# A graph layer with a mixture of experts: VectorE's edge loop with 12 chunks in its body, a smaller bias load, 12 last gathers and no drain of Pool

## The chip, the cores and the metric

The kernel runs on one core of a Trainium2 chip. The core has TensorE (PE in the profile, its weight loads PEld), VectorE (DVE), ScalarE (ACT), Pool (POOL) and SyncE (SP), each with an instruction stream of its own, and 16 DMA engines that serve the queues of all of them. The metric is the device time of one launch in microseconds (us), as the median of several runs.

## The reference, cut to what matters

There are 12,500 nodes with 256 features and 200,000 edges with 128 features, sorted by destination. First comes one attention layer over the edges, then a feed-forward layer of 8 experts, each node going to one.

```
h = layernorm(x) @ Wn.T + bn;  e = edge_attr @ We.T + be
a = leaky_relu(sum((h[src] + e) * attn))             # one score per edge
a = exp(a - segment_max(a, dst)[dst]);  a = a / (segment_sum(a, dst)[dst] + 1e-16)
x = x + relu(segment_sum(h[src] * a, dst))
h = layernorm(x);  p = softmax(h @ gate_w + gate_b);  idx = argmax(p)
pos = rank of the node among those of its expert;  kept = pos < C
x = x + (relu(h @ w1[idx] + b1[idx]) @ w2[idx] + b2[idx]) * p[idx] * kept
```

## The kernel before

The program is written engine by engine, with semaphores between them, in four blocks. At a block's end every engine drains and meets the others at a barrier; the instructions of a block's end bear the number of the block's first line (L95, L552, L1068, L1385).

**Prepare** normalises the nodes and writes a table `node_rows`: 256 features and one score column per node.

**Edges** goes through 104 chunks of 16 steps. A step is a tile of up to 128 edges that go to one tile of 128 nodes; there are 1660 steps, so that the last chunk has 12 real ones and 4 of padding. For each step Pool gathers the 128 source rows (L619, `gathered`, three buffers, 16 gathers per chunk). It may gather for a chunk when TensorE has summed that step of three chunks before. VectorE has the most kinds of work: for chunk c it reads 32 table entries into registers (L885 to L887), rescales the open node tile (L867, the "factor instruction", the first big one of a chunk), adds the 16 step sums from PSUM into `node_sums` (L870), and between them, ahead of time, works on the next chunk's scores (L742, then L755, the "raw score", which adds the gathered score column to the edges' own part) and on the dot products of the edge features two chunks on (L718; 98 of the 104 chunks have such). ScalarE builds a one-hot matrix per step with the softmax weight in it, and TensorE multiplies it with the gathered rows (L1019). The raw score of chunk c + 1 stands among the steps of chunk c, about 12 us ahead of chunk c + 1's factor instruction, since the segment maximum, the exponentials and the rescale factor come between.

The function `in_threes` lays out each engine's chunks: a loop whose body is three chunks (the buffers come in threes), with straight code ahead of it and behind it. VectorE's main loop goes over chunks 3 to 92; chunk 93 on is straight, and from chunk 96 on it has no dot products. Each engine has such a loop of its own.

At the end of the edge stage SyncE loads what the next stage needs: `gate_x_first`, `gate_w` (as 256 pieces of 32 bytes) and `gate_b`, the 8 gate biases, which it spreads over 128 partitions and 14 places (1792 pieces of 32 bytes). They go through SyncE's queue to the same 16 DMA engines as the gathers.

**Route** normalises the nodes again in 15 batches, takes the gate's logits, gives each node a slot in its expert's list, and lets Pool scatter the rows into `expert_rows` (L1368, 98 scatters). The running count of each expert goes from batch to batch in a small tile `carry`.

**Experts** loads slot rows, turns them with TensorE (L1497), splits each factor into a high and a low part for three products (L1524 and L1540), and Pool scatters the rows to the output (L1753).

Of the kernel before, what the change touches and what calls it, by code (L numbers as in the profile page):

```python
# [26 lines left out]
ALU = mybir.AluOpType  # L27
# [12 lines left out]
def ceil_div(a, b):  # L40
    return -(-a // b)


class Sizes:


    def __init__(self, x, src, edge_attr, w1):
        self.nodes, self.dim = x.shape
        self.edges = src.shape[1]
        self.edge_dim = edge_attr.shape[1]  # L50
        self.experts, _, self.hidden = w1.shape
# [8 lines left out]
        assert self.last_edges < P and self.chunks > self.dot_chunks > 6  # L60
        self.step_blocks = ceil_div(self.chunks * CHUNK_STEPS, P)
# [21 lines left out]
def prepare(nc, z, x, src, dst, Wn, bn, We, be, attn, T, D):  # L83
# [11 lines left out]
    with ExitStack() as ctx:  # L95
# [57 lines left out]
        block = ctx.enter_context(nc.Block())  # L153
# [371 lines left out]
def in_threes(engine, start, end, group):  # L525


    numbered = lambda a, b: [(c % 3, c // 3, c) for c in range(a, b)]
    a, b = min(end, 3 * ceil_div(start, 3)), max(start, 3 * (end // 3))
    if start < a:  # L530
        group(numbered(start, a))
    if b - a > 3:
        with engine.Fori(a // 3, b // 3) as n:
            group([(i, n, 3 * n + i) for i in range(3)])
    elif a < b:
        group(numbered(a, b))
    if max(a, b) < end:
        group(numbered(max(a, b), end))


def edges(nc, z, edge_attr, x, gate_w, gate_b, T, D, acc):
# [10 lines left out]
    with ExitStack() as ctx:  # L552
# [51 lines left out]
        block = ctx.enter_context(nc.Block())  # L604

        @block.gpsimd
        def _(pool):
            def group(chunks):
                for i, n, c in chunks:
                    of = lambda g: T["first_src"][:, c * G + g:c * G + g + 1] if early(c, 3) else idx[i][:, g:g + 1]  # L610
                    if not early(c, 3):
                        pool.wait_ge(idx_loaded[i], 16 * n)
                    for g in range(G):
                        if g % 4 == 0:
                            if not early(c, 3):

                                pool.wait_ge(step_summed, (c - 3) * G + g + 4)
                            pool.sem_inc(z.passed, 1)
                        pool.indirect_dma_start(rows[i][:, g, 0:W], None, D["table"][:, :],  # L619
                                                bass.IndirectOffsetOnAxis(of(g), 0)).then_inc(gathered[i], 16)  # L620

            in_threes(pool, 0, 3, group)
            in_threes(pool, 3, C, group)

        @block.sync
        def _(sp):
# [72 lines left out]
            sp.dma_start(T["gate_b"][:], gate_b.rearrange("(a b e) -> a b e", a=1, b=1).to_broadcast([P, 2 * z.turn, z.experts]))\  # L699
# [5 lines left out]
        def _(v):  # L705
# [22 lines left out]
            def score_steps(i, n, c, columns, ahead):  # L728
# [19 lines left out]
                def raw_scores():  # L748
                    if ahead:
                        keep_dots(ahead[2])  # L750
                    v.wait_ge(gathered[i], 16 * G * (n + 1))
# [3 lines left out]
                    nc.vector.tensor_tensor(raw[:], rows[i][:, :, W - 1], aligned[:], ALU.add).then_inc(raw_ready, 1)  # L755
# [152 lines left out]
            in_threes(v, 3, DC - 3, group)  # L908
# [69 lines left out]
        def _(pe):  # L978
# [35 lines left out]
            def tile(i, c, g):  # L1014
# [4 lines left out]
                nc.tensor.matmul(sums[g % RING][:, 0:S], onehot[:, g % RING, :], rows[i][:, g, 0:S],  # L1019
# [35 lines left out]
def route(nc, z, x, gate_w, gate_b, w1, b1, w2, b2, T, D, acc, out, F):  # L1055
# [12 lines left out]
    with ExitStack() as ctx:  # L1068
# [20 lines left out]
        carry = sb("carry", [P, E])  # L1089
# [15 lines left out]
        block = ctx.enter_context(nc.Block())  # L1105
# [94 lines left out]
        def _(v):  # L1200
# [28 lines left out]
            def choose(b):  # L1229
# [11 lines left out]
                nc.vector.tensor_tensor(lg, lg, gb[:, 0:k, :], ALU.add).then_inc(lg_ready, 1)  # L1241
# [9 lines left out]
                nc.vector.tensor_copy(hot[:, :, 0], carry[:])  # L1251
# [5 lines left out]
                link(nc.vector.tensor_copy(carry[:], cum[:, :, k]))  # L1257
# [28 lines left out]
            link(nc.vector.memset(carry[:], 0.0))  # L1286
# [88 lines left out]
def experts(nc, z, w1, b1, w2, b2, T, D, out, F):  # L1375
# [6 lines left out]
    HR, RAW, M, R = 4, 3, 2, z.slot_row  # L1382
    WEIGHT, MEAN, RSTD, ID = range(z.dim, R)
    turns = E // 2
    with ExitStack() as ctx:  # L1385
# [30 lines left out]
        block = ctx.enter_context(nc.Block())  # L1416
# [72 lines left out]
        def _(pe):  # L1489
# [55 lines left out]

            turn_rows(0, 0, 0, True)
# [215 lines left out]
def gnn_moe(nc, x, src, dst, edge_attr, Wn, bn, We, be, attn, gate_w, gate_b, w1, b1, w2, b2, out):  # L1762
    z = Sizes(x, src, edge_attr, w1)
    with ExitStack() as ctx:
# [24 lines left out]
        with ExitStack() as sums:  # L1789
            with ExitStack() as gnn:  # L1790
# [12 lines left out]
                    "gate_b": right("gate_bias", [P, 2 * z.turn, z.experts]),  # L1803
# [31 lines left out]
```

## Time and profile before

| | us |
|---|---|
| median of 3 runs | 3239.71 (3236.94 to 3240.38) |
| profiled execution | 3239.16 |
| its span in the trace | 3237.4 |
| edge stage, first gather to last VectorE step | 168 to 2296 |
| route | 2297 to 2466 |
| experts | 2466 to 3237 |
| busy in the span: PE, DVE, ACT, POOL | 2529.6, 2112.1, 1912.2, 1912.8 |

No engine is busy all the time over the span, as the three stages have different limits. The rows below are those of single stretches. In all of them times count from the span's start, and "idle before" an instruction is the time in which its engine showed no work, put down to what released it; "issue" is time for which the profile shows no other engine's or DMA's event.

### The profile page before, as it was taken

Reading aid. Unit: us, or ns where it says so; the run is one execution under the profiler, and the core shown is the slowest. Engines: PE = TensorE matmul, PEld = TensorE weight load, DVE = VectorE, ACT = ScalarE, POOL = GpSimd, SP = SyncE. Lnnn points to the kernel's source line nnn. Section 1 sums busy time; section 2 is a strip of 40 time slices with the busy share of each in tenths; the row PEclk is TensorE's granted clock in tenths of the full one; section 3 lists DMA queues with packets and bytes.
Section 4 is the critical chain, followed back from the end, with each engine's and each line's share of the span. In section 5 each row is a group of like instructions: output and inputs, shape, how many; then the busy total and the mean of one; then the engine's idle time right before and its main releaser. Section 6 shows DMA issues by size and latency. Waiting matters only on the chain. (4 is left out here: it accounts for less than half of the span.)

```text
span 3237.4 us, 56761 instructions
## 1 busy us (share of the span) xinstructions
PE 2529.6 (78%) x9025; PEld 1725.8 (53%) x9025; DVE 2112.1 (65%) x9709; ACT 1912.2 (59%) x4950; POOL 1912.8 (59%) x1951
## 2 busy tenths in 40 slices
PE   6937777777777777777777677775895999999997
PEld 5724444434344434434444343442684888888886
DVE  6766666666666666666666666674794666666665
ACT  3646566566666566566566566675883555555554
POOL 4077777777777777777777777777272222222222
PEclk8967666677766677677666767777656999999999
DMA  6666666566666666666555555544484212222210
GB/s 196 198 191 172 171 171 171 162 181 171 171 168 171 168 171 171 172 171 175 150 158 158 157 158 159 159 123 119 144 270 115 61 49 52 71 59 69 73 32 15
DMA packets 439742, 459.05 MB, mean 142 GB/s; under 512 B 88524, under 2 KB 370179, under 8 KB 439487
## 3 DMA queue, kind: packets, MB, share of 16 engines
q0 software_dynamic: 109776, 244.14, 27.8%
q1 hardware_dynamic: 302731, 186.22, 20.2%
q10 hardware_dynamic: 26980, 26.23, 2.6%
q14 instruction: 209, 1.71, 0.2%
q8 instruction: 46, 0.75, 0.1%
HBM read 388.31 MB, written 76.38 MB: 144 GB/s over the span
## 5 line engine op out<-in xcount | busy, mean ns | idle before, releaser
L619 POOL DMA_INDIRECT gathered<-node_rows,chunk_src x1616 | 1546.7, 957 | 492.3 <-issue 440.8
L1019 PE MATMUL sums<-gathered,onehot 128*128 128x257 f32 x3328 | 1439.0, 563 | 455.7 <-DVE node_sums L870 205.3
L1019 PEld LDWEIGHTS sums<-gathered,onehot 128*128 128x128 f32 x3328 | 779.4, 268 | 930.4 <-issue 397.1
L949 ACT ACTIVATE onehot<-dist,prob,neg_prob 128x128 f32<-128x128 f32 x1664 | 805.8, 484 | 508.2 <-PE sums L1019 501.6
L870 DVE TENSOR_TENSOR node_sums<-sums,node_sums 128x257 f32 x1560 | 648.7, 416 | 71.1 <-DVE node_sums L870 33.9
L938 ACT ACTIVATE dist<-iota,neg_pos 128x128 f32<-128x128 f32 x1664 | 643.8, 387 | 8.2 <-issue 8.1
L1753 POOL DMA_INDIRECT out<-slot_out,slot_rows x128 | 182.7, 1428 | 595.8 <-DVE slot_out L1683 363.9
L718 DVE CUSTOM_DVE_ANT_0 edge_rows<-edge_rows,we_attn 128x128 f32<-128x128 f32 x1568 | 433.2, 281 | 6.6 <-DMA edge_rows<-in_edge_attr 6.6
L1630 DVE TENSOR_TENSOR h_low<-h_raw,h_high 128x492 fp32r<-128x492 f32 x256 | 169.9, 669 | 262.6 <-ACT h_high L1592 262.4
L867 DVE SCALAR_TENSOR_TENSOR node_sums<-node_sums,factor,sums 128x257 f32 x104 | 50.2, 483 | 414.4 <-PE sums L1019 231.0
L1589 ACT ACTIVATE h_raw<-exp_psH,b1s 128x492 f32<-128x492 f32 x256 | 174.0, 680 | 102.5 <-PE exp_psH L1524 92.7
L742 DVE COPY aligned_dots<-dots 128x1 f32 x1664 | 233.2, 145 | 0.2
L1524 PE MATMUL exp_psH<-x_high,w_high 128*128 128x492 f32 x512 | 200.1, 391 | 5.2 <-issue 3.2
L1540 PE MATMUL exp_psY<-h_high,w_high 128*128 128x492 f32 x512 | 199.9, 390 | 0.0
L1524 PE MATMUL exp_psH<-x_high,w_low 128*128 128x492 f32 x512 | 198.0, 387 | 0.0
L1524 PE MATMUL exp_psH<-x_low,w_high 128*128 128x492 f32 x512 | 197.9, 387 | 0.0
L1540 PE MATMUL exp_psY<-h_high,w_low 128*128 128x492 f32 x512 | 197.1, 385 | 0.0
L1540 PE MATMUL exp_psY<-h_low,w_high 128*128 128x492 f32 x512 | 197.0, 385 | 0.0
L920 ACT ACTIVATE expd<-centred 16x128 f32<-16x128 f32 x104 | 32.1, 308 | 271.1 <-DVE centred L840 271.1
L1592 ACT ACTIVATE h_high<-exp_psH,b1s 128x492 fp32r<-128x492 f32 x256 | 173.5, 678 | 0.0
L1558 ACT ACTIVATE slot_yT<-exp_psY,b2s 128x492 f32<-128x492 f32 x64 | 42.9, 672 | 187.2 <-PE exp_psY L1540 187.2
L1368 POOL DMA_INDIRECT expert_rows<-slot_row,slot_of x98 | 99.3, 1013 | 56.5 <-issue 25.3
(230 smaller groups left out, 3132.3 us busy)
## 6 DMA issues: line engine op xcount, KB each, us to landing
edge_rows<-in_edge_attr SPq DMA_DIRECT2D x195, 512.0 KB
gathered<-node_rows,chunk_src POOLq DMA_INDIRECT x1616
w_raw<-in_L_ffn_w SPq DMA_DIRECT2D x16, 1024.0 KB, 9.4
expert_rows<-zeros SPq DMA_DIRECT2D x64, 249.8 KB
slot_rows<-expert_rows SPq DMA_DIRECT2D x31, 499.7 KB
node_rows<-node_row ACTq DMA_DIRECT2D x13, 903.0 KB, 7.9
node_x<-in_x ACTq DMA_DIRECT2D x13, 896.0 KB, 7.0
out<-slot_row SPq DMA_DIRECT2D x13, 896.0 KB, 5.2
```

What stands on the lines that cost most here:

```text
L619: pool.indirect_dma_start(rows[i][:, g, 0:W], None, D["table"][:, :], bass.IndirectOffsetOnAxis(of(g), 0)).then_inc(gathered[i], 16)
L718: op = nc.vector.tensor_tensor_reduce(out=ea[r][:, g % H, :], in0=ea[r][:, g % H, :], in1=T["we"][:], scale=1.0, scalar=0.0, op0=ALU.mult, ...
L742: op = nc.vector.tensor_copy(aligned[:, g:g + 1], dots[:, ds(columns[g], 1)])
L870: nc.vector.tensor_tensor(at, sums[g % RING][:, 0:S], at, ALU.add).then_inc(step_added, 1)
L938: nc.scalar.activation(dist[:, g % RING, :], T["iota"][:], ACT.Abs, bias=T["neg_pos"][:, ds(c * G + g, 1)])\
L949: nc.scalar.activation(onehot[:, g % RING, :], dist[:, g % RING, :], ACT.Relu, scale=neg_prob[i][:, g:g + 1], bias=prob[i][:, g:g + 1]).th ...
L1019: nc.tensor.matmul(sums[g % RING][:, 0:S], onehot[:, g % RING, :], rows[i][:, g, 0:S], start=True, stop=True).then_inc(step_summed, 1)
L1524: op = nc.tensor.matmul(psH[f % HR][:, 0:z.block], w[:, k, f * P:(f + 1) * P].bitcast(F32R), xT[:, k, :].bitcast(F32R), start=(k == 0 and ...
L1540: op = nc.tensor.matmul(psY[n][:, 0:z.block], w[:, k, n * P:(n + 1) * P].bitcast(F32R), h[:, k, :].bitcast(F32R), start=(k == 0 and part = ...
L1589: nc.scalar.activation(h_raw[:, f % RAW, :], psH[f % HR][:, 0:z.block], ACT.Relu, bias=b1s[i][:, f:f + 1])\
L1592: nc.scalar.activation(h_high[:, f, :].bitcast(F32R), psH[f % HR][:, 0:z.block], ACT.Relu, bias=b1s[i][:, f:f + 1]).then_inc(relu_ready, 1)
L1753: pool.indirect_dma_start(out[:, :], bass.IndirectOffsetOnAxis(xs[b][:, t, ID:ID + 1].bitcast(I32), 0), total[b % 2][:, t, :], None, bound ...
```

## The change

It has six parts.

1. VectorE's main loop is laid out with 12 chunks in its body (`in_threes` with k = 4). The loop now goes over chunks 12 to 83, in 6 passes; 3 to 11 and 84 to 94 are straight code.
2. `gate_b` is loaded as 8 values per partition, not 14 times 8, and the addition to the logits repeats it.
3. Pool gathers 12 times for the last chunk. Its raw score is made in two instructions (128x12, and 128x4 with the twelfth column repeated), and TensorE's last four steps read the twelfth step's rows.
4. All four blocks end without the drain of Pool's sequencer.
5. Route's `carry` tile goes; the next batch copies the count from the previous batch's sums.
6. In the experts block TensorE multiplies 20 times into PSUM tiles, with no use made of the results, ahead of the first turned rows.

```diff
-def in_threes(engine, start, end, group):
+def in_threes(engine, start, end, group, k=1):
...
-    a, b = min(end, 3 * ceil_div(start, 3)), max(start, 3 * (end // 3))
+    a, b = min(end, 3 * k * ceil_div(start, 3 * k)), max(start, 3 * k * (end // (3 * k)))
...
-        with engine.Fori(a // 3, b // 3) as n:
-            group([(i, n, 3 * n + i) for i in range(3)])
+        with engine.Fori(a // (3 * k), b // (3 * k)) as n:
+            group([(i % 3, n * k + i // 3, 3 * k * n + i) for i in range(3 * k)])
...
-        block = ctx.enter_context(nc.Block())
+        block = ctx.enter_context(nc.Block(no_gpsimd_drain=True))
...
+                    real = z.steps - c * G if isinstance(c, int) and c == C - 1 else G
...
-                    for g in range(G):
+                    for g in range(real):
...
-            sp.dma_start(T["gate_b"][:], gate_b.rearrange("(a b e) -> a b e", a=1, b=1).to_broadcast([P, 2 * z.turn, z.experts]))\
+            sp.dma_start(T["gate_b"][:], gate_b.rearrange("(a e) -> a e", a=1).to_broadcast([P, z.experts]))\
...
-                    v.wait_ge(gathered[i], 16 * G * (n + 1))
+                    v.wait_ge(gathered[i], 16 * G * n + 16 * real)
...
-                    nc.vector.tensor_tensor(raw[:], rows[i][:, :, W - 1], aligned[:], ALU.add).then_inc(raw_ready, 1)
+                    op = nc.vector.tensor_tensor(raw[:, 0:real], rows[i][:, 0:real, W - 1], aligned[:, 0:real], ALU.add)
...
-            in_threes(v, 3, DC - 3, group)
+            in_threes(v, 3, DC - 3, group, 4)
...
+                at = min(g, z.steps - c * G - 1) if isinstance(c, int) and c == C - 1 else g
...
-                nc.vector.tensor_copy(hot[:, :, 0], carry[:])
+                if b > 0:
+                    before = sizes[b - 1]
+                    nc.vector.tensor_copy(hot[:, :, 0], hots(before)[1][:, :, before])
...
-                link(nc.vector.tensor_copy(carry[:], cum[:, :, k]))
...
+            for n in range(WARM):
+                nc.tensor.matmul(psH[n % HR][:, 0:z.block], F["w1_high"][:, 0, 0:P].bitcast(F32R),
+                                 F["w1_low"][:, 0, 0:z.block].bitcast(F32R), start=True, stop=True)
             turn_rows(0, 0, 0, True)
```

VectorE's stream, at the end of its main loop's body and behind it, before the change. L533 is the loop's own; the rows behind the branch are the first of chunk 93, L718 and L742 a dot product and the alignment of its result.

```order
L870 TENSOR_TENSOR node_sums<-sums,node_sums 128x257
L854 ISA
L854 SCALAR_TENSOR_TENSOR factor<-open_node,rescale,other_node 128x1
L533 REGISTER_ALU
L533 COMPARE_AND_BRANCH
L885 TENSOR_LOAD chunk_offsets
L886 ISA x2
L887 ISA x2
L867 ISA
L867 SCALAR_TENSOR_TENSOR node_sums<-node_sums,factor,sums 128x257
```

The same place after it; here the rows behind the branch are those of chunk 84.

```order
L878 TENSOR_TENSOR node_sums<-sums,node_sums 128x257
L862 ISA
L862 SCALAR_TENSOR_TENSOR factor<-open_node,rescale,other_node 128x1
L534 REGISTER_ALU
L534 COMPARE_AND_BRANCH
L893 TENSOR_LOAD chunk_offsets
L894 ISA x2
L895 ISA x2
L875 ISA
L875 SCALAR_TENSOR_TENSOR node_sums<-node_sums,factor,sums 128x257
```

The rows of a chunk read alike; what moved is the branch. The body had 412 rows of this listing and has 1630, and the whole stream of VectorE had 3124 and has 6379.

Pool's stream at the end of the edge stage, before.

```order
L619 DMA gathered<-node_rows,chunk_src 128x258 x4
L533 REGISTER_ALU
L533 COMPARE_AND_BRANCH
L619 DMA gathered<-node_rows,chunk_src 128x258 x32
L552 UNCONDITIONAL_BRANCH
L1357 UNCONDITIONAL_BRANCH
L1363 IOTA slot_row 128x7
```

And after.

```order
L621 DMA gathered<-node_rows,chunk_src 128x258 x4
L534 REGISTER_ALU
L534 COMPARE_AND_BRANCH
L621 DMA gathered<-node_rows,chunk_src 128x258 x28
L553 UNCONDITIONAL_BRANCH
L1366 UNCONDITIONAL_BRANCH
L1372 IOTA slot_row 128x7
```

Pool's loop is as it was, and the two straight chunks behind it have 28 gathers rather than 32.

TensorE's stream where route ends and the experts begin, before.

```order
L1333 MATMUL route_ps<-hot_sums,all_ones 128x24
L1068 UNCONDITIONAL_BRANCH
L1488 UNCONDITIONAL_BRANCH
L1497 MATMUL exp_psT<-ident,slot_xn 128x123 x8
L1524 MATMUL exp_psH<-x_high,w_high 128x492
```

And after; `w_low` and `w_high` are the split weights of the first expert.

```order
L1342 MATMUL route_ps<-hot_sums,all_ones 128x24
L1077 UNCONDITIONAL_BRANCH
L1497 UNCONDITIONAL_BRANCH
L1556 MATMUL exp_psH<-w_low,w_high 128x492 x20
L1506 MATMUL exp_psT<-ident,slot_xn 128x123 x8
L1533 MATMUL exp_psH<-x_high,w_high 128x492
```

Twenty matmuls of 492 columns stand ahead of the eight transposes.

## Rows read from the trace of the kernel before

**Rows 1.** What engines waited for: engine, line <- releaser: total us, times, longest us.

```profile
POOL gathered L619 <- issue: 454.8, 1493, 0.3
...
DVE node_sums L867 <- PE sums L1019: 231.0, 75, 3.6
...
DVE node_sums L867 <- issue: 183.4, 29, 6.7
...
DVE raw_score L755 <- DMA gathered<-node_rows,chunk_src: 33.3, 5, 22.4
```

**Rows 2.** Timeline of Pool: start us, us, line, operation, tiles [idle before <- releaser].

```profile
249.34 0.97 POOL L619 DMA_INDIRECT gathered<-node_rows,chunk_src  x1 [0.30 <-PE sums L1019]
...
2206.98 0.95 POOL L619 DMA_INDIRECT gathered<-node_rows,chunk_src  x1 [0.30 <-issue]
...
2248.25 0.95 POOL L619 DMA_INDIRECT gathered<-node_rows,chunk_src  x1 [0.30 <-issue]
...
2267.03 0.94 POOL L619 DMA_INDIRECT gathered<-node_rows,chunk_src  x1 [0.30 <-issue]
```

**Rows 3.** Timeline of VectorE, factor instruction of three successive chunks, over a back edge.

```profile
977.58 0.48 DVE L867 SCALAR_TENSOR_TENSOR node_sums<-node_sums,factor,sums 128x257 f32 x1 [3.08 <-PE sums L1019]
...
1000.70 0.48 DVE L867 SCALAR_TENSOR_TENSOR node_sums<-node_sums,factor,sums 128x257 f32 x1 [6.35 <-issue]
...
1020.16 0.48 DVE L867 SCALAR_TENSOR_TENSOR node_sums<-node_sums,factor,sums 128x257 f32 x1 [3.12 <-PE sums L1019]
```

**Rows 4.** Timeline of VectorE, an early raw score and a factor instruction in straight code.

```profile
234.68 0.18 DVE L755 TENSOR_TENSOR raw_score<-gathered,aligned_dots 128x16 f32<-128x16 f32 x1 [5.14 <-DMA gathered<-node_rows,first_src]
...
2118.77 0.48 DVE L867 SCALAR_TENSOR_TENSOR node_sums<-node_sums,factor,sums 128x257 f32 x1 [2.91 <-PE sums L1019]
```

**Rows 5.** Timeline of VectorE, raw scores and factor instructions of the last chunks.

```profile
2209.83 0.18 DVE L755 TENSOR_TENSOR raw_score<-gathered,aligned_dots 128x16 f32<-128x16 f32 x1 [6.39 <-DMA gathered<-node_rows,chunk_src]
...
2247.75 0.18 DVE L755 TENSOR_TENSOR raw_score<-gathered,aligned_dots 128x16 f32<-128x16 f32 x1 [22.37 <-DMA gathered<-node_rows,chunk_src]
...
2259.71 0.48 DVE L867 SCALAR_TENSOR_TENSOR node_sums<-node_sums,factor,sums 128x257 f32 x1 [2.90 <-PE sums L1019]
...
2263.13 0.17 DVE L755 TENSOR_TENSOR raw_score<-gathered,aligned_dots 128x16 f32<-128x16 f32 x1
...
2277.19 0.17 DVE L755 TENSOR_TENSOR raw_score<-gathered,aligned_dots 128x16 f32<-128x16 f32 x1
```

**Rows 6.** DMA issues in 2220 to 2250 us: queue, count, KB, us to landing.

```profile
gate_bias<-in_L_ffn_gate_b SPq DMA_DIRECT2D x1, 56.0 KB, 21.1
...
gate_weights<-in_L_ffn_gate_w SPq DMA_DIRECT2D x1, 8.0 KB, 5.0
```

**Rows 7.** Stretches: us, busy (x) of PE, PEld, DVE, ACT, POOL; PEclk, DMA share, GB/s.

```profile
2232.00:2236.00 4.00, 0.00 (x0) 0.00 (x0) 0.00 (x0) 0.00 (x0) 3.08 (x4) 0.50 0.05 5
2455.00:2466.00 11.00, 0.00 (x0) 0.00 (x0) 0.00 (x0) 0.00 (x0) 0.97 (x1) 0.50 0.04 14
```

**Rows 8.** Instructions of line 1068 (end of route): duration ns min/median/max, first and last start.

```profile
L1068 POOLq DRAIN  x1: 8060/8060/8060, 2457.9 to 2457.9; - x1
```

**Rows 9.** Timeline of Pool, start of the route stage.

```profile
2296.93 0.14 POOL L1363 IOTA slot_row<- 128x7 int32 x1 [28.96 <-POOLq L552]
...
2317.03 1.04 POOL L1368 DMA_INDIRECT expert_rows<-slot_row,slot_of  x1 [19.96 <-DVE slot_of L1273]
```

**Rows 10.** Chain of waits in 2440 to 2500 us: start us, us, what.

```profile
2471.88 1.92 PE exp_psT L1497 x8
...
2473.82 0.67 DVE x_high L1612
...
2475.79 12.81 PE exp_psH L1524 x48
2488.60 0.84 PE exp_psT L1497 x8
2489.45 10.72 PE exp_psY L1540 x48
```

More of the change, by code:

```diff
@@ L60, in __init__ @@
         assert self.last_edges < P and self.chunks > self.dot_chunks > 6
+        assert 0 < self.steps - (self.chunks - 1) * CHUNK_STEPS <= CHUNK_STEPS
         self.step_blocks = ceil_div(self.chunks * CHUNK_STEPS, P)
@@ L603, in edges @@
         no_max = sb("no_max", [1, 1])
-        block = ctx.enter_context(nc.Block())
+        block = ctx.enter_context(nc.Block(no_gpsimd_drain=True))
         @block.gpsimd
@@ L750, in raw_scores @@
                         keep_dots(ahead[2])
-                    v.wait_ge(gathered[i], 16 * G * (n + 1))
+                    ends_here = isinstance(c, int) and c == C - 1
+                    real = z.steps - c * G if ends_here else G
+                    v.wait_ge(gathered[i], 16 * G * n + 16 * real)
                     v.wait_ge(aligned_ready, c + 1)
@@ L754, in raw_scores @@
                         v.wait_ge(score_ready, c)
-                    nc.vector.tensor_tensor(raw[:], rows[i][:, :, W - 1], aligned[:], ALU.add).then_inc(raw_ready, 1)
+                    op = nc.vector.tensor_tensor(raw[:, 0:real], rows[i][:, 0:real, W - 1], aligned[:, 0:real], ALU.add)
+                    if real < G:
+                        op = nc.vector.tensor_tensor(raw[:, real:G], rows[i][:, real - 1:real, W - 1].to_broadcast([P, G - real]),
+                                                     aligned[:, real:G], ALU.add)
+                    op.then_inc(raw_ready, 1)
                 def scores():
@@ L1018, in tile @@
                     pe.wait_ge(step_added, c * G + g - RING + 1)
-                nc.tensor.matmul(sums[g % RING][:, 0:S], onehot[:, g % RING, :], rows[i][:, g, 0:S],
+                at = min(g, z.steps - c * G - 1) if isinstance(c, int) and c == C - 1 else g
+                nc.tensor.matmul(sums[g % RING][:, 0:S], onehot[:, g % RING, :], rows[i][:, at, 0:S],
                                  start=True, stop=True).then_inc(step_summed, 1)
@@ L1088, in route @@
         hot_all, cum_all = (sb(n, [P, E * (2 * U + 1)], BF16) for n in ("hot", "hot_sums"))
-        carry = sb("carry", [P, E])
         picked, place, over, slot_f = sb("picked", [P, E, 2 * U]), sb("place", [P, 2 * U]), sb("over", [P, 2 * U]), sb("slot_f", [P, 2 * U])
@@ L1104, in route @@
         chain = sem("route_chain")
-        block = ctx.enter_context(nc.Block())
+        block = ctx.enter_context(nc.Block(no_gpsimd_drain=True))
         end = lambda b: firsts[b] + sizes[b]
@@ L1240, in choose @@
                                              wide(row[:, 0:k, RSTD]), ALU.mult))
-                nc.vector.tensor_tensor(lg, lg, gb[:, 0:k, :], ALU.add).then_inc(lg_ready, 1)
+                nc.vector.tensor_tensor(lg, lg, gb[:].unsqueeze(1).to_broadcast([P, k, E]), ALU.add).then_inc(lg_ready, 1)
                 v.wait_ge(lg_ready, b + 1)
@@ L1285, in _ @@
                 nc.vector.memset(share[:, :, e:e + 1], e / E)
-            link(nc.vector.memset(carry[:], 0.0))
+            link(nc.vector.memset(hots(sizes[0])[0][:, :, 0], 0.0))
             v.wait_ge(w_summed, 1)
@@ L1381, in experts @@
     E, NB, K1, K2, TB, PR = z.experts, z.blocks, z.k1, z.k2, 4, z.slot_tile
-    HR, RAW, M, R = 4, 3, 2, z.slot_row
+    HR, RAW, M, R, WARM = 4, 3, 2, z.slot_row, 20
     WEIGHT, MEAN, RSTD, ID = range(z.dim, R)
@@ L1415, in experts @@
             sem("y_turned"), sem("y_scaled"))
-        block = ctx.enter_context(nc.Block())
+        block = ctx.enter_context(nc.Block(no_gpsimd_drain=True))
         def number(m, i, b):
@@ L1802, in gnn_moe @@
                     "gate_w": right("gate_weights", [P, z.k1, z.experts]),
-                    "gate_b": right("gate_bias", [P, 2 * z.turn, z.experts]),
+                    "gate_b": right("gate_bias", [P, z.experts]),
                 }
```

2 lines of the change are left out of this document (1 added, 1 removed).

## The prediction

> **What bounds the kernel now.** Read the waits first. Of the edge stage's gathers on Pool, 1493 started after an idle time put down to "issue", the longest of them 0.3 us; VectorE's factor instruction (the first of each chunk) waits 231.0 us in 75 chunks for TensorE and 183.4 us in 29 chunks for issue; and its raw score waits for gathered rows only 5 times, 33.3 us in all, 22.4 of it once [rows 1]. So VectorE has long holes, and Pool has none.
>
> Pool's timeline says the same as a clock. Its gathers come as 0.95 us of work and 0.30 idle, one after the other, from chunk 4 (249.34) to chunk 103 (2248.25): 1998.91 us for 99 chunks, 20.19 each, and the last one ends at 2267.03 + 0.94 = 2267.97 [rows 2]. VectorE's own period, factor to factor, is 1020.16 - 1000.70 = 19.46 us inside the loop's body, and 1000.70 - 977.58 = 23.12 over a back edge [rows 3]. With one back edge in three chunks that is (23.12 + 2 x 19.46) / 3 = 20.68, just above Pool's 20.19: VectorE falls behind by half a microsecond per chunk. Its buffers (three chunks deep) swallow that. At the start it is the one that waits, 5.14 us at 234.68 [rows 4], and at chunk 100 it waits for rows again, 6.39 us at 2209.83 [rows 5], because the chunks after the last dot products are shorter for it. Pool's stream therefore sets when the edge stage can end, from its first chunk to its last, and VectorE's lag is gone before the end.
>
> Then come two serial places. Chunk 101's raw score waits 22.37 us, to 2247.75 [rows 5], although Pool issued the last gather of that chunk long before (chunk 100 ended at 2206.98 + 0.95 = 2207.93 and its score began 1.90 later; chunk 101 follows 20 us on) [rows 2, 5]. What lies there is the gate's bias load, 21.1 us to landing [rows 6]; in 2232 to 2236 the DMA engines move 5 GB/s, though Pool issues on [rows 7]. And between route and experts no engine works from 2456 on: Pool's sequencer drains for 8.06 us from 2457.9 [rows 8].
>
> **The change part by part.**
>
> *The loop body of 12.* Body chunks 3 to 92 had 29 back edges; 12 to 83 in bodies of 12 have 5, and the rest is straight code. Price of a back edge: 183.4 / 29 = 6.32 against 231.0 / 75 = 3.08 [rows 1], so 3.24 us, and 24 x 3.24 = 78 us of VectorE's time. All of it lies beside Pool's stream, which doesn't slow for VectorE and won't speed up for it. VectorE goes from half a microsecond slower than Pool to 0.5 faster, and waits for rows instead. I take 0. What covers the gain is Pool's 20.19; with Pool faster, it would be up to 78.
>
> A rule speaks against this step. What the rows show: straight code beyond the loop has a hole of 2.91 us at 2118.77, no longer than in the body [rows 3, 4]. The Trainium skill, "Advanced Engine Details and Errata", section "ISA Cache", says that an engine holds 32 KB of instructions in two lines of 256; VectorE's new body has 1630 rows and could not stay there, so that every pass is fetched anew. What that could cost here is the slower rival below.
>
> *The small bias load and the 12 last gathers.* They only work together. Without the load's 1792 pieces of 32 bytes (now 128), chunk 101's rows land 1.90 us after Pool, as chunk 100's did: 2207.93 + 16 x 1.252 + 1.9 = 2229.9 (1.252 from the 15 steps between the two last rows of [rows 2]). The other loads stay; gate_w took 5.0 us [rows 6], with 256 such pieces. At the old rate, 1792 in 21.1 us, the 384 pieces left make at most 4.5 us, so 2234.4 at the latest. From a raw score to its factor is 2259.71 - 2247.75 = 11.96, and on to the next raw score 2263.13 - 2259.71 = 3.42 [rows 5]. VectorE then is ready for chunk 102's at 2245.3 to 2249.8, and that chunk's rows land at 2247.95 + 1.9 = 2249.8: no delay is left even at the late end. The last chunk's twelfth gather ends at 2248.25 + 11 x 1.252 + 0.95 = 2262.97 [rows 2], so its rows are there at 2264.9; VectorE is ready at 2249.8 + 11.96 + 3.42 = 2265.2 by its longest step and a little earlier by its other. The last raw score moves from 2277.19 [rows 5] to about 2264.9: **-12.3**, with -12.0 for the slower step. From there to the route's first instruction at 2296.93 [rows 9] is VectorE's and TensorE's own work, unchanged. The load alone would give 2247.94 + 20.03 (the last of 16 gathers ends at 2267.97) + 1.9 = 2269.9, so 7.3; the 12 gathers alone 0, as chunk 101 would still start the chain at 2247.75. The extra raw-score instruction (128 x 4) costs at most another 0.17 [rows 5], and is inside the rounding.
>
> *No drain of Pool.* Four drains go. Those of prepare and edges end long before the last engine does: Pool's first route instruction waited 28.96 us for the others at 2296.93 [rows 9]. Nothing from these. Route's is on the path: 2457.9 + 8.06 = 2466.0 [rows 8], and the first transpose of the experts follows by way of one load at 2471.88 [rows 10]. Pool's last scatter had ended, no engine ran from 2455 to 2466 but Pool with 0.97 us [rows 7]. I take the whole length, **-8.1**, bounds 0 and -8.1. At the kernel's end there is one more; its price isn't in a row that I lean on, and I put it at **-0.5** as an estimate, between nothing and a microsecond.
>
> *Route.* The `carry` copy goes from each of 15 batches; Pool's scatters set that stage's pace, and it shows in the first batch alone, where Pool waits 19.96 us for slots [rows 9]. One small copy is about as long as the raw score, 0.17 us [rows 5]: **-0.2**.
>
> *Twenty matmuls ahead of the first transposes.* The few words on the change don't name them. TensorE had a granted clock of 0.50 while it idled before [rows 7], 1.2 of 2.4 GHz. Its first 8 transposes took 1.92 us and the first 48 matmuls 12.81; the next ones 0.84 and 10.72 [rows 10]. So at most 1.1 + 2.1 = 3.2 us are to be had, and the 2.09 are on the path only if the clock holds through the 2 us in which VectorE splits x between the transposes' end at 2473.80 and 2475.79 [rows 10]. Against it, 20 cold matmuls take 20 x 12.81 / 48 = 5.3 us by the mean of that first row, and more if all run at the lower level (twice 10.72 / 48 each, 8.9 us). They can start at the barrier, which lies 2471.88 - 2466.0 = 5.9 us ahead of the transposes, so the worst is 3.0 late. Between -3.2 and +3.0 I take **-1.0**: a warm start for the transposes, little for the rest.
>
> Sum: -12.3 - 8.1 - 0.5 - 0.2 - 1.0 = **-22.1 us**, against the profiled execution's 3239.16 (span 3237.4), which is 0.55 below the median of the runs, 3239.71: 3217.1, and I say **3217**.
>
> **The rivals.**
>
> *The drain's time stays.* The wait is for something that the barrier or the next load would wait for too (the change doesn't do there what it says). For it: no row shows what the 8.06 us are spent on. Against: every engine had stopped, and nothing was moving but the 14 GB/s of 2455 to 2466 [rows 7]. Time: 3217 + 8 = 3225.
>
> *The bias load isn't what holds chunk 101.* Then the stage ends where it did: 3217 + 12 = 3229. For it: the rows show the two only at the same time. Against it: 5 GB/s in the very stretch, and a landing of 21.1 us beside a wait of 22.37 [rows 5 to 7].
> By the Trainium skill, "DMA: Bandwidth & Descriptors", section "Queues, rings and completion order", a DMA engine takes turns between queues packet by packet, so that gathers would be slowed and not stopped, and the time would tend to this rival; the 22.37 us wait doesn't agree with a mere slowing.
>
> *VectorE is the bound after all.* If Pool's steady 20.19 were VectorE's pace handed back through the buffers, the 78 us would come off: 3217 - 78 = 3139. Against it: a Pool that waits shows it, and its idle times never pass 0.3 us [rows 1]; and at 234.68, with VectorE waiting for it, Pool had the same pace [rows 2, 4].
>
> *Slower: long code starves VectorE.* If the instructions of the long body and the straight stretches come late once a chunk, at the back edge's price of 3.24 us, VectorE needs 19.46 + 3.24 = 22.7 against Pool's 20.19, and 2.5 x 92 chunks = 230 us come on top: 3447. It decides as soon as the late fetch costs over 20.19 - 19.46 = 0.73 us per chunk. Against it is the straight code's hole of 2.91 us [rows 4].
>
> **How the numbers follow.** Forecast 0.80 (its own range 3212 to 3222: -2.2 to +4.0 for the clock around what I took, half a microsecond for the end, the rest for single runs); drain stays 0.08; bias load innocent 0.03; these two together, 3237, 0.03; VectorE the bound 0.03; starved 0.03. Range 3211 to 3228: it takes in the forecast and the rival of the drain, and leaves out 0.12 and a little of the forecast's tails. A measurement of this kernel can tell about 0.2%, 6.5 us, from no change. Faster by more are the forecast, either of the two stays alone and VectorE the bound, 0.94; within 0.2% both together, 0.03; slower the starved one, 0.03.
>
> **What would show it.** Right: Pool's gathers still at 0.30 us idle and 20.19 us per chunk, four fewer in all; VectorE's raw scores waiting for gathered rows all along (some 0.7 us in most chunks); no wait near 22 us at chunk 101; route's first instruction at about 2284.6; no drain after the last scatter, and the first transposes about 20 us earlier than 2471.88. Wrong: Pool's period moving with VectorE's; holes of some 6 us ahead of the factor instruction in straight code; a new idle stretch after the last scatter; transposes later than the slot rows' landing.

## The result and the profile after

The changed kernel takes 3209.69 us (median of 5 runs, 3206.98 to 3211.14), the kernel before 3236.94 (5 runs): a ratio of 0.991 with a 95% interval of 0.9896 to 0.9924, so 27.25 us less. The prediction said 3217 and a range down to 3211: right in direction, 7.3 us too high, and 1.3 below its range. The profiled execution took 3209.76 us, its span is 3208.0; before it was 3237.4.

The waits of the changed kernel, in the form of [rows 1] (engine, line <- releaser: total us, times, longest us); L621 was L619, L875 was L867, L759 was L755.

```profile
POOL gathered L621 <- issue: 467.6, 1535, 0.3
...
DVE node_sums L875 <- PE sums L1028: 297.2, 98, 3.3
...
DVE raw_score L759 <- DMA gathered<-node_rows,chunk_src: 138.9, 78, 5.7
...
DVE node_sums L875 <- issue: 35.3, 6, 6.6
```

Pool still never waits longer than 0.3 us. VectorE's waits for issue are 6 rather than 29, and what it gains there it now waits for gathered rows: 78 times, 138.9 us. The time of the back edges (the branches from a loop's end to its head) is not on the path; it changed its name.

Pool's timeline at the points of [rows 2] and at the route's start, and VectorE's last raw scores as in [rows 5].

```profile
248.27 0.95 POOL L621 DMA_INDIRECT gathered<-node_rows,chunk_src  x1 [0.30 <-issue]
...
2245.56 0.94 POOL L621 DMA_INDIRECT gathered<-node_rows,chunk_src  x1 [0.30 <-issue]
...
2259.28 0.94 POOL L621 DMA_INDIRECT gathered<-node_rows,chunk_src  x1 [0.30 <-issue]
...
2281.92 0.15 POOL L1372 IOTA slot_row<- 128x7 int32 x1 [21.70 <-POOLq L553]
...
2438.78 0.98 POOL L1377 DMA_INDIRECT expert_rows<-slot_row,slot_of  x1 [0.30 <-issue]
```

```profile
2227.90 0.18 DVE L759 TENSOR_TENSOR raw_score<-gathered,aligned_dots 128x16 f32<-128x16 f32 x1 [5.70 <-DMA gathered<-node_rows,chunk_src]
...
2262.58 0.17 DVE L759 TENSOR_TENSOR raw_score<-gathered,aligned_dots 128x12 f32<-128x12 f32 x1 [0.31 <-DMA gathered<-node_rows,chunk_src]
2262.67 0.15 DVE L761 TENSOR_TENSOR raw_score<-gathered,aligned_dots 128x4 f32<-128x4 f32 x1
```

Chunk 101's score waits 5.70 us, not 22.37. The last gather ends at 2259.28 + 0.94 = 2260.22, and the last score follows 2.4 us later.

The chain of waits where the experts begin, as in [rows 10] (start us, us, what).

```profile
2441.73 7.34 PE exp_psH L1556 x20
2449.07 0.44 PE exp_psT L1506 x4
...
2452.07 10.90 PE exp_psH L1533 x48
2462.97 0.84 PE exp_psT L1506 x8
2463.81 10.72 PE exp_psY L1549 x48
```

The drain is gone. The last scatter begins at 2438.78, and the experts' first instruction follows 2.9 us later; before it was 11.0.

Cut at the same events in both traces, the 29.4 us between the two spans lie here:

| stretch | before, us | after, us | change | predicted |
|---|---|---|---|---|
| launch to chunk 4's first gather | 249.34 | 248.27 | -1.1 | 0 |
| from there to chunk 103's first gather | 1998.91 | 1997.29 | -1.6 | 0 |
| from there to route's first instruction | 48.68 | 36.36 | -12.3 | -12.3 |
| from there to Pool's last scatter | 158.32 | 156.86 | -1.5 | -0.2 |
| from there to the experts' first instruction | 10.99 | 2.91 | -8.1 | -8.1 |
| from there to the first product with w2 (exp_psY) | 23.0 | 21.9 | -1.1 | -1.0 |
| from there to the end of TensorE's last product | 732.3 | 729.2 | -3.1 | 0 |
| from there to the end | 15.9 | 15.2 | -0.7 | -0.5 |

Four of the sum's five terms came in near their price, one of them, the matmuls', by two errors that cancel. What was missed lies in four stretches that were taken to stay as they were, or nearly: the first two, route's from its first instruction to the last scatter, and the experts' from the first product with w2 on.

The row of -3.1 is one event. TensorE's timeline of the kernel before, at the back edge of its loop over the experts:

```profile
2846.38 0.39 PE L1540 MATMUL exp_psY<-h_low,w_high 128*128 128x492 f32 x1
2846.60 0.39 PE L1540 MATMUL exp_psY<-h_high,w_low 128*128 128x492 f32 x1
2850.21 0.49 PE L1524 MATMUL exp_psH<-x_high,w_high 128*128 128x492 f32 x1 [3.22 <-issue]
2850.53 0.38 PE L1524 MATMUL exp_psH<-x_low,w_high 128*128 128x492 f32 x1
```

The same place in the changed kernel:

```profile
2820.86 0.39 PE L1549 MATMUL exp_psY<-h_low,w_high 128*128 128x492 f32 x1
2821.09 0.39 PE L1549 MATMUL exp_psY<-h_high,w_low 128*128 128x492 f32 x1
2821.38 0.48 PE L1533 MATMUL exp_psH<-x_high,w_high 128*128 128x492 f32 x1
2821.70 0.38 PE L1533 MATMUL exp_psH<-x_low,w_high 128*128 128x492 f32 x1
```

A hole of 3.22 us "for issue" stands behind the back edge before, and not after ("issue" is time for which the profile shows no other engine's or DMA's event). Everywhere else in that stage the two traces keep within 0.2 us of each other.

### The profile page after: what moved, and what is told of

Read it like the earlier page. It is cut to its first block and busy times, and to the rows that moved or that the text cites. A ratio compares the mean times of both kernels' runs of the same rounds, so it can differ in the third digit from the quotient of the medians.

```text
span 3208.0 us, 56559 instructions
## 1 busy us (share of the span) xinstructions
PE 2513.0 (78%) x9045; PEld 1691.1 (53%) x9045; DVE 2115.6 (66%) x9694; ACT 1908.0 (59%) x4950; POOL 1905.8 (59%) x1947
## 5 line engine op out<-in xcount | busy, mean ns | idle before, releaser
L621 POOL DMA_INDIRECT gathered<-node_rows,chunk_src x1612 | 1541.4, 956 | 491.0 <-issue 453.6
L1028 PE MATMUL sums<-gathered,onehot 128*128 128x257 f32 x3328 | 1396.4, 546 | 432.1 <-DVE node_sums L878 216.9
L1028 PEld LDWEIGHTS sums<-gathered,onehot 128*128 128x128 f32 x3328 | 747.4, 258 | 886.6 <-ACT onehot L957 408.9
L878 DVE TENSOR_TENSOR node_sums<-sums,node_sums 128x257 f32 x1560 | 647.3, 415 | 64.6 <-DVE node_sums L878 28.9
L875 DVE SCALAR_TENSOR_TENSOR node_sums<-node_sums,factor,sums 128x257 f32 x104 | 50.1, 482 | 332.5 <-PE sums L1028 297.2
L991 PE MATMUL psA<-ident,score 128*16 128x128 f32 x104 | 39.9, 383 | 132.8 <-DVE score L769 132.3
```

The costliest lines, as they stand in the source:

```text
L878: nc.vector.tensor_tensor(at, sums[g % RING][:, 0:S], at, ALU.add).then_inc(step_added, 1)
```

## The experiments

Times are medians, with the ratio to the kernel before on the same chip and its 95% interval where one was measured. "C4 to C103" is the way from chunk 4's first gather to chunk 103's.

### Each part alone

VectorE's body of 12 (with `in_threes` as in the change; all edits here are cut to the lines that matter).

```diff
-            in_threes(v, 3, DC - 3, group)
+            in_threes(v, 3, DC - 3, group, 4)
```

> The kernel before with VectorE's loop body of 12 chunks alone. Theory (Pool's gather stream bounds the edge stage): no change, 3237 within 2 us; VectorE's raw scores wait for gathered rows all along, Pool's period stays 20.0 to 20.2 us per chunk, and chunk 101 still waits about 22 us for its rows behind the bias load, so that the gathered rows of chunk 103 end the stage as before. Rival (VectorE is the bound): 24 back edges of 3.24 us come off, 3159. Rival (long code starves VectorE): holes over 3.8 us ahead of the factor instruction in most chunks and a time far above 3237.

3233.61 us, ratio 0.9984 (0.9975 to 0.9994). Neither the 78 us of the one rival nor the other's starvation, but not nothing: C4 to C103 took 1996.4 us rather than 1998.9, and from there to the last raw score 27.8 rather than 28.9. Chunk 101 still waited 22.2 us. More on the first of these below.

The small bias load.

```diff
-            sp.dma_start(T["gate_b"][:], gate_b.rearrange("(a b e) -> a b e", a=1, b=1).to_broadcast([P, 2 * z.turn, z.experts]))\
+            sp.dma_start(T["gate_b"][:], gate_b.rearrange("(a e) -> a e", a=1).to_broadcast([P, z.experts]))\
...
```

> The kernel before with the small gate bias load alone. Theory (the 1792 small pieces hold chunk 101's rows): the 22.4 us wait at chunk 101 goes, all 16 gathers of the last chunk land 1.9 us after Pool at about 2270, and the time falls by 7.3 us to 3229.6. Rival (the load isn't what holds them): the wait stays near 22 us, 3237.

3233.27 us, ratio 0.9986 (0.9977 to 0.9996). VectorE's last two raw scores in that run:

```profile
2244.51 0.18 DVE L755 TENSOR_TENSOR raw_score<-gathered,aligned_dots 128x16 f32<-128x16 f32 x1 [2.98 <-DMA gathered<-node_rows,chunk_src]
...
2264.92 0.18 DVE L755 TENSOR_TENSOR raw_score<-gathered,aligned_dots 128x16 f32<-128x16 f32 x1 [5.50 <-DMA gathered<-node_rows,chunk_src]
```

The load lands in 5.0 us rather than 21.1, no wait for gathers is longer than 5.5, and the last raw score comes 21.9 us behind chunk 103's first gather rather than 28.9: 7.0 us less, where 7.3 were expected. The median fell by 5.0 us, with an interval of 1.3 to 7.4. So the small pieces did hold chunk 101, and the rival is out. How much they held shows in the stretch of 2232 to 2236 us, where before 5 GB/s were moved [rows 7]; the same one in the changed kernel (us, busy of PE, PEld, DVE, ACT, POOL; PEclk, DMA share, GB/s):

```profile
2232.00:2236.00 4.00, 3.14 (x14) 1.78 (x12) 2.92 (x11) 1.51 (x8) 3.09 (x4) 0.94 0.41 104
```

Pool issues four gathers in each; with the load gone they are also served. The gathers' own DMA queue in that stretch (packets, MB, share), first before and then in the changed kernel:

```profile
q0 software_dynamic: 3, 0.01, 0.5%
```

```profile
q0 software_dynamic: 149, 0.42, 40.7%
```

The rule of the Trainium skill by which DMA engines take turns between queues ("DMA: Bandwidth & Descriptors", "Queues, rings and completion order") would have had the gathers slowed and not stopped; 5 GB/s against 104, and three packets against 149, are nearer to stopped.

12 last gathers.

```diff
-                    for g in range(G):
+                    for g in range(real):
```

> The kernel before with 12 gathers for the last chunk alone. Theory: no change, 3237 within 2 us, since chunk 101's rows, held by the bias load to about 2247, start the chain of the last three chunks and VectorE needs chunk 103's rows only at 2277. Rival (Pool's last gather sets the end by itself): 4 x 1.25 = 5.0 us less, 3232.

3239.05 us, ratio 1.0002 (0.9992 to 1.0011). Its raw scores:

```profile
2248.31 0.18 DVE L758 TENSOR_TENSOR raw_score<-gathered,aligned_dots 128x16 f32<-128x16 f32 x1 [22.27 <-DMA gathered<-node_rows,chunk_src]
...
2277.61 0.17 DVE L758 TENSOR_TENSOR raw_score<-gathered,aligned_dots 128x12 f32<-128x12 f32 x1
```

Alone the four gathers are worth nothing, since VectorE, held by chunk 101, comes to the last score 14 us after the end of the last gather. With the small load beside them they are worth the other 5 of the 12.3.

No drain of Pool.

```diff
-        block = ctx.enter_context(nc.Block())
+        block = ctx.enter_context(nc.Block(no_gpsimd_drain=True))
...
```

> The kernel before with no drain of Pool at the end of the four blocks, and nothing else. Theory: the 8.06 us ahead of the experts' barrier go and 0.7 at the kernel's end, 3228.2. The experts' own stretch from its barrier to TensorE's last matmul stays as it was, 755.3 us by the trace of before (2466.17 to 3221.49), with TensorE's stall of 3.2 us at about 2847 in it. Rival (the drain's time comes back elsewhere): 3236.

3226.62 us, ratio 0.9961 (0.9947 to 0.9975): 11.6 us less than the 3238.26 beside it, where 8.8 were priced. From the last scatter's end to the experts 1.9 us rather than 10.0, and 0.7 less at the kernel's end; that is 8.8. The stretch that was to stay as it was did not: the hole of 3.2 us on TensorE is gone, though nothing in the experts' code was edited. Something else had moved. TensorE's part of the block's end, first before and then without the drain:

```profile
L1068 PEldq EVENT_SEMAPHORE  x1: 51/51/51, 2466.2 to 2466.2; - x1
```

```profile
L1068 PEldq EVENT_SEMAPHORE  x2: 51/51/51, 2443.7 to 2459.3; - x2
```

Without the drain each engine but Pool has one instruction more at a block's end. Three blocks end before the experts' loop, so that TensorE's loop begins three instructions later in its code.

### The place of TensorE's code

The 20 matmuls alone, on the kernel before.

```diff
+            for n in range(WARM):
+                nc.tensor.matmul(psH[n % HR][:, 0:z.block], ...
```

> The kernel before with the 20 matmuls ahead of the experts' first transposes alone. Theory A (they move TensorE's code by 40 instructions, so that the loop over the experts begins past a border at which its instructions are fetched): about 1.1 us come off at the start, and the 3.2 us stall behind the back edge at about 2847 is gone too, 3237 - 4.4 = 3232.5. Theory B (a warmer clock only): 1.1 us, with the 3.2 us stall still there, 3235.8.

3234.60 us, ratio 0.9982 (0.9972 to 0.9991). There is no hole behind the back edge; the stretch from the first psY product to the last is 729.2 us rather than 732.3. The start of the experts is 0.2 us shorter here. So the matmuls' larger part was not the clock either.

One and two matmuls instead of 20, on the changed kernel.

```diff
-    HR, RAW, M, R, WARM = 4, 3, 2, z.slot_row, 20
+    HR, RAW, M, R, WARM = 4, 3, 2, z.slot_row, 1
```

> The changed kernel with one matmul in place of 20 ahead of the transposes, so that TensorE's code is moved by 2 instructions. In the trace of before, 3 instructions ran between the back edge and the stall of 3.2 us; theory A (place of the code): a shift of 2 leaves the loop's first instructions ahead of the border, and the stall of about 3.2 us is back at about 2818. Theory B (the warm start, or the run, took the stall away): that can't be told from this run alone; with the cold start the stall is back too, but then it is in the run with 2 matmuls as well. The first 48 products take 12.8 us again rather than 10.9, with the transposes 5.7 us behind the barrier rather than 7.2.

> The changed kernel with 2 matmuls in place of 20, TensorE's code moved by 4 instructions. Theory A (place of the code): 4 is enough to bring the loop's first instruction to the border or past it, so the stall of 3.2 us behind the back edge is absent; the start is as cold as with one matmul. Theory B (warm start or chance): the stall is as with one matmul.

3212.37 and 3206.35 us, a single run each, and neither has the hole. With one matmul it was expected back, and that missed. The theory had left out the three instructions of the block ends, found afterwards in the run without drains: in the changed kernel the code is already three instructions further, and the run with one matmul is at 3 + 2 = 5. The two runs therefore don't test it. The same two edits on the kernel before do (the loop with the matmuls as above).

```diff
-    HR, RAW, M, R = 4, 3, 2, z.slot_row
+    HR, RAW, M, R, WARM = 4, 3, 2, z.slot_row, 1
```

> The kernel before with a single matmul ahead of the experts' transposes: TensorE's code from there on is moved by 2 instructions (a weight load and a matmul), and nothing else. Theory A (place of the code; in the trace of before, 3 instructions ran behind the back edge, then came the stall): 2 are too few, and the stall of about 3 us behind the back edge is there. Theory B (the drains' absence or the run's chance took the stall away in the run without drains): the stall is there too; it is told from A by the run with 2 matmuls.

> The kernel before with two matmuls ahead of the transposes, TensorE's code moved by 4 instructions. Theory A: 4 bring the loop's first instruction past the border, so there is no stall behind the back edge, and the stretch from the first psY product to TensorE's last is 729.2 us and not 732. Theory B: the stall of about 3 us is there.

The products with `x_high` and `w_high` in 2700 to 3000 us, by line (count | busy us, mean ns | idle before): first with one matmul, then with two.

```profile
L1524 PE MATMUL exp_psH<-x_high,w_high 128*128 128x492 f32 x208 | 81.7, 393 | 2.9 <-issue 2.9
```

```profile
L1524 PE MATMUL exp_psH<-x_high,w_high 128*128 128x492 f32 x208 | 81.0, 389 | 0.0
```

One matmul (2 instructions): hole of 2.9 us, the whole run 3239.10 us. Two matmuls (4 instructions): none, and 3228.74 us. These are single runs, and they differ by 10.4 us, more than the hole; what bears on the question is the hole itself. The trace's records of TensorE's sequencer show it to the instruction. Before, the back edge itself takes 3.78 us, hidden behind queued products; then three instructions run in 0.33 us, and the fourth comes 3.5 us behind the branch. With a shift of 2 a single one runs, at 0.06, and the next at 3.33. With shifts of 3, 4, 5 and more all run on. It is no wait for another engine: the semaphore that the third instruction waits for was last raised 0.3 us ahead of the branch's end, and with a shift of 2 the hole stands ahead of another instruction. And around each of these back edges, with a hole or without, an instruction queue brings two packets of 16 KB, as here in 2842 to 2851 us before (DMA queue, kind: packets, MB, share):

```profile
q8 instruction: 2, 0.03, 1.7%
```

The second of them starts 0.83 us behind the branch's end and takes 1.09. All this fits one reading: the loop's head lay three instructions ahead of the end of a piece of code that is fetched as a whole; TensorE came to that end at once and waited for the next fetch.
The Trainium skill, "Advanced Engine Details and Errata", section "ISA Cache", gives a line as 16 KB, 256 instructions; the packets agree, and a hole that moves by two instructions when the code does is what a border between lines would make.

### Pool and VectorE

The changed kernel with the body of 3 again.

```diff
-            in_threes(v, 3, DC - 3, group, 4)
+            in_threes(v, 3, DC - 3, group)
```

> The changed kernel with VectorE's loop body of 3 chunks again. Theory (Pool bounds the stage): same time as the changed kernel, 3209.7 within 2 us, since VectorE's lag of some 16 us at chunk 96 is caught up by chunk 99, ahead of the last gathers. Rival (the longer body is worth something once the end is free): up to 78 us above 3209.7.

3212.71 us, ratio to before 0.9911 (0.9893 to 0.9930), against 3209.69 for the changed kernel and 3211.33 when it was measured again. That is 3.0 us above the changed kernel, where 2 were allowed for, but the ratio to before is the same (0.991 for both), and nothing like the rival's 78 us has come. C4 to C103 is 1999.3 us.

What the loop would be worth if Pool had less to do: 14 gathers per chunk, with a body of 12 and with one of 3. The rows of two steps per chunk are left out, so the results are not the reference's.

```diff
-                    real = z.steps - c * G if isinstance(c, int) and c == C - 1 else G
+                    real = z.steps - c * G if isinstance(c, int) and c == C - 1 else G if early(c, 3) else 14
...
```

> The changed kernel with 14 gathers rather than 16 for each chunk from 3 on but the last (the rows of two steps are stale, so a part of the edges is left out of the sums). Pool then needs 14 x 1.26 = 17.6 us per chunk. Theory (Pool bounds the edge stage, VectorE close behind with 19.5 us in the body and 3.2 for each of 5 back edges): VectorE becomes the bound at about 19.6 us per chunk, some 45 to 55 us less than the changed kernel: 3155 to 3165. Rival (Pool's pace was never the bound): 3210.

> The same as the run with 14 gathers and a body of 12 chunks, with a body of 3 instead (the rows of two steps per chunk stale here too). Theory: VectorE is the bound with 29 back edges, 20.7 us per chunk, and all 24 x 3.24 = 78 us of them now count: 3233 to 3243, so lighter gathers bring nothing, and 78 us lie between the two runs. Rival (the back edges are hidden by something other than Pool's gathers): the two runs within 10 us of each other.

3092.72 and 3172.29 us, a single run each. The difference, 79.6 us, is the price of 24 back edges that was worked out from [rows 1], 78. Both are some 65 us lower than they were put. The expectation had counted the chunks with dot products alone: the last eight, without them, take VectorE some 14 us each where Pool's 20 had paced them, and chunks 4 to 93 took 19.25 us on the average with the body of 12, not 19.6. So lighter gathers gain even with the body of 3. Pool's waits in the run with 12 (first), and with 3:

```profile
POOL gathered L621 <- PE sums L1028: 149.0, 173, 4.5
```

```profile
POOL gathered L621 <- PE sums L1028: 246.7, 203, 4.8
```

A Pool that is not the bound shows it, with holes up to 4.5 and 4.8 us for a buffer. In the kernels before and after no hole passes 0.3 us.

Dot products over 16 features, to see what stretches gathers; the other 112 are left out of the scores.

```diff
-                    op = nc.vector.tensor_tensor_reduce(out=ea[r][:, g % H, :], in0=ea[r][:, g % H, :], in1=T["we"][:],
+                    op = nc.vector.tensor_tensor_reduce(out=ea[r][:, g % H, 0:16], in0=ea[r][:, g % H, 0:16], in1=T["we"][:, 0:16],
...
```

> The changed kernel with VectorE's dot products over 16 of the 128 edge features (the other 112 are left out of the scores), so that its longest series of instructions with two operands in SBUF shrinks and the number of instructions stays. In the trace of the changed kernel 174 gathers of the loop take 1.00 to 1.11 us instead of 0.95, and a dot product runs beside 74% of these and beside 23% of the others. Theory (dot products stretch the gathers): fewer than 60 stretched ones, and the way from chunk 4's first gather to chunk 103's is 1984 to 1988 us instead of 1997.3; the whole 3197 to 3201. Rival (something that merely falls beside them, as SyncE's DMA issues): some 170 stretched and 1996 to 1998, so 3207 to 3211.

3195.46 us, one run; C4 to C103:

```profile
246.74 0.94 POOL L621 DMA_INDIRECT gathered<-node_rows,chunk_src  x1 [0.30 <-issue]
...
2230.85 0.94 POOL L621 DMA_INDIRECT gathered<-node_rows,chunk_src  x1 [0.30 <-issue]
```

1984.1 us, with 40 gathers over 1.00 us rather than 174: as the theory said, though the whole is 1.5 us below what it gave. VectorE's dot products cost Pool's stream some 13 us, by 0.1 us on one gather in nine.
The Trainium skill, "GPSIMD Engine Reference", "Key points", says that Pool shares its SBUF interfaces with VectorE and contends with VectorE instructions that have two inputs in SBUF; this run agrees.
The run also makes the 1.7 us understandable by which Pool's way is shorter with a body of 12 (1996.3 to 1997.6 in six runs, mean 1996.9; 1997.8 to 1999.4 in eight with 3, mean 1998.6). Pool's idle time on this way is 482.5 to 482.7 us in all fourteen, so the 1.7 lie in the gathers' own time: 155 to 176 of them take over 1.00 us with a body of 12, 167 to 185 with 3. That there are fewer because VectorE then stands otherwise against the gathers is argued, not shown.

### Fewer matmuls ahead of the transposes

```diff
-    HR, RAW, M, R, WARM = 4, 3, 2, z.slot_row, 20
+    HR, RAW, M, R, WARM = 4, 3, 2, z.slot_row, 14
```

> The changed kernel with 14 matmuls ahead of the transposes instead of 20. In its trace the granted clock rises 5.9 us into the 20, in the 14th or 15th, while VectorE's last turned row is ready 5.9 us behind the barrier; the transposes then wait for the six further matmuls until 7.2. Theory: with 14 the transposes begin at 5.9 instead of 7.2 and run at the full clock: 1.2 us less than the run of the changed kernel beside it, so about 3208.5. Rival (the clock needs the whole 20 to stay up): transposes at 5.9 but 1.9 us long, and the first 48 products 12 us or more, so no gain.

> The changed kernel once more, as the measure for the run with 14 matmuls on the same chip: 3209.7 within 2 us; no stall behind TensorE's back edge, Pool's way from chunk 4 to chunk 103 within 1996 to 1997.5 us, transposes 7.2 us behind the experts' barrier. How the time from the launch to the first gather varies between profiled runs (163.4 to 170.5 us so far) is the main reason for any difference beyond that.

3207.76 us (3206.04 to 3209.27) with 14, and 3211.33 (3207.35 to 3213.82) for the changed kernel again; by their ratios to before, 0.9907 (0.9892 to 0.9922) and 0.9915 (0.9902 to 0.9929), they can't be told apart. The chain with 14, and the clock (us, busy of PE, PEld, DVE, ACT, POOL; PEclk):

```profile
2443.93 0.66 PE exp_psT L1506 x4
...
2447.16 12.46 PE exp_psH L1533 x48
2459.61 0.84 PE exp_psT L1506 x8
2460.46 10.72 PE exp_psY L1549 x48
```

```profile
2443.90:2445.50 1.60, 1.06 (x8) 0.83 (x8) 0.89 (x2) 0.00 (x0) 0.00 (x0) 1.00 0.72 134
2445.50:2448.00 2.50, 0.84 (x4) 0.78 (x5) 1.51 (x3) 0.00 (x0) 0.00 (x0) 1.00 1.02 271
2448.00:2452.00 4.00, 4.00 (x13) 3.27 (x12) 0.67 (x1) 1.82 (x4) 0.00 (x0) 0.57 0.57 108
```

The transposes begin 5.6 us behind the barrier instead of 7.2, at 2.4 GHz; through VectorE's split, in which TensorE idles, the clock still stands at 1.00; then, with the products begun, it falls to 1.2 GHz for a while (0.57 in the mean of 2448 to 2452), and the 48 products take 12.46 instead of 10.91. From the barrier to the first psY product it is 21.9 us in both. The theory missed, and the gain at one end was paid at the other.

## Why the prediction was too high

**The bound, right.** Pool's stream set the edge stage's end before and after. The loop's 78 us are real and are hidden, as the light runs show. VectorE's lag was smaller than the prediction had it from one pass of the loop: 20.39 us per chunk from factor to factor in chunks 4 to 93 before, not 20.68, against Pool's 20.2. The body of 12 alone gave 4.6 us (interval 1.9 to 8.1) and not 0; 1.7 are Pool's shorter way, 1.2 the last score's in the profiled run, and the rest can't be told from the scatter of runs.

**The bias load with the 12 gathers, right in mechanism and nearly in size.** -12.3 predicted, -12.3 in the trace; 7.3 against 7.0 for the load alone, 0 for the gathers alone. That the first pair agrees to the tenth is chance: the last raw score comes 11.9 us earlier, and 0.4 come from the stretch behind it, which was taken as unchanged.

**Pool's drain, right for itself, wrong in what came with it.** The -8.1 and -0.5 measured -8.1 and -0.7. The step that failed is the one that took each edit at its price where it stands, and the rest of the experts' stage as unchanged: the sum had no term for code that is moved. The extra instruction at three block ends, like the matmuls, carries TensorE's loop past the border of a fetch, for another -3.1. Without these the changed kernel would have taken some 3212.8 us, inside the range. In the trace before this stood as one wait "for issue" of 3.22 us in 732; the prediction did not ask what it was.

**The matmuls, right in size by chance.** -1.0 predicted, -1.1 in this trace, but made up otherwise. The prediction took a warm start for the transposes and little for the rest. The 20 matmuls took 7.34 us, so the transposes began 7.2 us behind the barrier and not 5.6: +1.6. From their start to the first product it took 3.16 us rather than 3.91: -0.8. The clock held through VectorE's split (1.00 in 2448.9 to 2452), and the 48 products took 10.90 rather than 12.81: -1.9. Over all profiled runs the way to the first psY product is 22.1 us with 20 matmuls (seven runs, 21.8 to 22.8) and 23.1 with none, one or two (nine runs, 22.5 to 24.0).

**Route, mis-sized.** -0.2 was put on the `carry` copy; -1.5 came. In nine profiled runs with this edit, first to last scatter takes 138.1 us (138.0 to 138.2), in eight without it 138.9 (138.3 to 139.3), and the first scatter comes 0.3 earlier. So some 1.1 us are put down to the edit, and the copy did not only stand in the first batch's way. That is argued: the edit was not run alone, and the runs without it differ among themselves by 1.0 in this stage.

**The base and the range.** The sum was set against one execution of 3239.16, and three runs; beside the changed kernel the median was 3236.94, 2.2 of the 7.3. In the profiled runs the first gather comes between 163.4 and 170.6 us, in kernels whose first stage is the same or nearly, so a large part of the scatter between runs is there. The range had a little for single runs and nothing at all for the stretches that were taken to be unchanged. Its low end missed by 1.3.

**The rivals.** None of them came: the drain's time did not stay, the bias load was the cause, VectorE was not the bound, and the straight code did not starve it.

## What to carry to other kernels

Time that an engine gains beside another's steady stream comes back as waits for that stream; a run with a lighter stream shows what it is worth later. Edits that add or take a few instructions ahead of a loop move its head against the borders of instruction fetches: look behind every back edge for a wait "for issue", and before crediting a gain to an edit, see whether a run with a few more harmless instructions gives the same. Two edits can each be worth little or nothing alone and more together, when one wait hides the other.

## What was not expected of the hardware

A hole of 2.8 to 3.2 us behind TensorE's back edge came and went with the place of its code: present in the four unmoved kernels and with a shift of 2 instructions, absent with 3 or more. While a load of 1792 pieces of 32 bytes, 56 KB in all, was under way, gathers of another queue all but stopped: in 2229 to 2242 us Pool issued 12 of them, and 11 packets of its queue moved, where the changed kernel moves 149 in 4 us. And Pool's gathers, whose data VectorE's dot products never touch, take 1.00 to 1.11 us instead of 0.95 now and then, 174 times beside whole dot products and 40 beside short ones.
